# Layer norm statistics moved to ScalarE and one step ahead, and the end of the softplus moved from GpSimd to VectorE, in a fused attention and expert layer

## The chip, the core and the metric

One Trainium2 chip, of which the kernel uses one core. A core has TensorE (PE, matrix products and transposes into PSUM), VectorE (DVE), ScalarE (ACT), GpSimd (POOL) and SyncE (SP, here only a queue of DMA issues). Each runs its own list of instructions in order, and the lists meet only through semaphores. The metric is the time of one execution in microseconds (us), the median of several runs.

## The reference, cut to what matters

The input x has 16 sequences of 512 tokens of 128 features, float32. Two blocks follow each other, both of the form x + layernorm(block(layernorm(x))):

```python
x = x + _layernorm(attn(_layernorm(x)))     # linear attention, 16 heads of 8
x = x + _layernorm(ffn(_layernorm(x)))      # 8 experts, the best 2 of each token

q, k = softplus(x @ Wq.T + bq), softplus(x @ Wk.T + bk);  v = x @ Wv.T + bv
kv  = cumsum(k[..., None] * v[..., None, :]);  k1 = cumsum(k)       # over the tokens
out = einsum(q, kv) / sum(q * k1)           # then out @ Wo.T + bo
```

So every token needs three means and variances in the first half: that of x (call it E), that of the attention's output (A), and that of the residual sum x1 (R), which feeds the gate and the experts. A fourth one at the very end is untouched here.

## The kernel before, in words

**Two halves.** The first half (0 to about 340 us) is a software pipeline over the 16 sequences in 18 steps. The second half (to about 640 us) runs 71 tiles of 256 gathered rows through the experts, and the last 20 us combine and store. Only leftovers of the first half (`beside`, for the last three sequences) run among the first tiles of the second.

**The pipeline.** In step i the stage with lag n works on sequence i - n (`OFFSETS`): E (lag 0) normalises x and transposes it; F (1) makes q, k, v and the softplus, and transposes q and k back; M (2) makes the running sums; O (3) transposes the attention's output and projects it; W and Q (4) make A's statistics and the residual; R (5) normalises the residual, makes the gate's logits and the choice of experts; S (6) scatters rows by indirect DMA. `run_steps` writes steps 0 to 7 and 16 to 17 out and runs 8 to 15 in a loop of two steps a turn. The order on each engine is that of its `step` function, written by hand.

**M, the core of a step.** A sequence has 4 chunks of 128 tokens. For chunk c, GpSimd's `outer_product` makes k times v (128x1024); TensorE's `prefix(at, c)` sums it over the tokens with a triangular matrix into two banks `kv_ps`, and adds the state so far; VectorE multiplies by q (`kv_product(at, c, 0)` and `(at, c, 1)`, one a bank), masks the new state (`keep_state`, for c below 3) and reduces (`summed`). `prefix(at, c)` with c over 0 needs the state that `keep_state(at, c - 1)` wrote. TensorE's `logits_of(R)`, behind the third state in its list, waits for it too:

```python
pe.wait_ge(state_sb, M[0] * (NT - 1) + NT - 1)
logits_of(R)
```

Behind it come `attention_transposed(O)`, `prefix(at, 3)`, the transposes of the normalised x (E), `projection(O)`, `ranks(R)`, and then the next step's q and k products and `prefix(at, 0)`. I call VectorE's second product of chunk 0 "the chunk 0 product", and its write of the third state "the third state".

**Statistics before.** For E, ScalarE sums x at the start of the step, and squares it about its mean behind the softplus (both with `accum_out`); `guess` is a logarithm and an exponential that give a first inverse root, and VectorE refines it with six small instructions on 4 columns (`newton_apart("e", ...)`), between its chunk 2 instructions. A's squares come from ScalarE (`squares_of`). R's statistics are four BN_STATS (`tile_sums`) and four BN_AGGR (`means`) on VectorE. A of this step and R of the step before share one `guess` and one refinement of 8 columns (`refine`).

**Softplus before.** ScalarE makes |z|, relu(z), exp and ln(1 + exp(-|z|)); GpSimd adds the last two (128x1024), between its products of chunks 2 and 3; then TensorE transposes (`soft_sum`).

Of the kernel before, what the change touches and what calls it, by code (L numbers as in the profile page):

```python
# [25 lines left out]
P = 128  # L26
# [23 lines left out]
OFFSETS = dict(E=0, F=1, M=2, O=3, Q=4, W=4, R=5, S=6)  # L50
# [19 lines left out]
def build(nc, x, params, w1, wexp, pad, out):  # L70
# [6 lines left out]
    with ExitStack() as ctx:  # L77
# [133 lines left out]
        apart, apart_late = ([bank[:, a + k * 2 * NT:a + (k + 1) * 2 * NT] for k in range(3)]  # L211
# [20 lines left out]
        lnexp = {k: sem(f"lnexp_{k}") for k in ("e", "ar", "c")}  # L232
        newton = {k: sem(f"newton_{k}") for k in ("e", "ar", "c")}
# [52 lines left out]
        def run_steps(eng, step, between={}):  # L286
# [6 lines left out]
            with eng.Fori(4, B // 2) as t:  # L293
                for u in range(2):
                    step(stages(2 * t + u, t, u))
            if B - 1 in between:
                between[B - 1]()
            for i in range(B, STEPS):
# [31 lines left out]
        def _(sp):  # L330
# [94 lines left out]
        def guess(act, key, j, p=0):  # L425

            if key == "ar":
                wait(act, stat["a"], (min(j + 1, B) if isinstance(j, int) else j + 1) * NT)
                wait(act, stat["r"], j * 2 * NT)
            elif key == "e":  # L430
                act.wait_ge(stat["e"], j * 9 + 9)
# [3 lines left out]
            var, scale = {"e": (e_squares[:], 1 / D), "ar": (mv["ar"][:, :, 1], 1.0), "c": (var_c[p][:], 1.0)}[key]  # L435
# [4 lines left out]

        def tile_sums(v, key, c, tile):
            v.bn_stats(st[key][:, c, :], tile).then_inc(stat[key], 1)

        def means(v, key, j, *read):
            hold(v, (stat[key], j * 2 * NT + NT), *read)
            for c in range(NT):
                v.bn_aggr(mv[key][:, c, :], st[key][:, c, :]).then_inc(stat[key], 1)

        def newton_part(v, key, j, part):

            a = nw[key]

            var, n, mean, sign = (e_squares[:], D, e_shift[:], 1.0) if key == "e" else (
                mv[key][:, :, 1], 1, mv[key][:, :, 0], -1.0)
            if part == 0:
                v.wait_ge(lnexp[key], j * 2 + 2)
                v.scalar_tensor_tensor(a[:, 2, :], var, n * EPS, a[:, 1, :], ALU.add, ALU.mult
                                       ).then_inc(newton[key], 1)
            elif part == 1:
                v.wait_ge(newton[key], j * 4 + 1)  # L460
                v.scalar_tensor_tensor(a[:, 3, :], a[:, 2, :], -0.5 / n, a[:, 1, :], ALU.mult, ALU.mult
                                       ).then_inc(newton[key], 1)
            elif part == 2:
                v.wait_ge(newton[key], j * 4 + 2)
                v.scalar_tensor_tensor(a[:, 4, :], a[:, 3, :], 1.5, a[:, 1, :], ALU.add, ALU.mult
                                       ).then_inc(newton[key], 1)
            else:
# [1057 lines left out]
```

## Time and profile before

| | |
|---|---|
| median of 3 runs | 664.93 us (664.79 to 666.2) |
| the profiled execution, its own time | 664.84 us |
| its span, first to last instruction | 662.9 us |
| busy, share of the span | PE 84%, DVE 79%, ACT 67%, POOL 68% |
| mean granted TensorE clock | 0.954 of full speed |

The shares are over both halves, and the halves differ: in the first 340 us VectorE is above 90% busy and TensorE at about the same, and in the second TensorE alone is. The change touches the first half, so what counts is one step of it: the busy time there, and who waits for whom between two equal points of two steps. A span of 20 us holds one step.

### The profile page before, as it was taken

The page shows a single profiled execution, that of the slowest core. Times are in us where ns is not written, and L with a number is a line of the kernel's source. Part 1 is how long each engine was busy: PE and PEld are TensorE (multiplying, and loading weights), DVE is VectorE, ACT ScalarE, POOL GpSimd, SP SyncE. Part 2 cuts the span into 40 slices and gives each one's busy share as a digit, 9 for nine tenths or more (in the row PEclk, how much of TensorE's full clock was granted, in tenths as well). Part 3 has the DMA queues.
Part 4 walks back from the last instruction along what each step waited for, and adds up shares of the span by engine and source line. Part 5 has one row for each costly group of instructions (what it writes and reads, how often), then busy time and mean ns, then how long its engine had stood idle before and what let it go on. Part 6 is the DMA issues. An engine that isn't in the chain of part 4 may idle for free. (4 is left out here: it accounts for less than half of the span.)

```text
span 662.9 us, 16280 instructions
## 1 busy us (share of the span) xinstructions
PE 556.6 (84%) x3990; PEld 450.1 (68%) x3991; DVE 522.9 (79%) x1808; ACT 447.3 (67%) x1377; POOL 452.7 (68%) x356
## 2 busy tenths in 40 slices
PE   7789888899888989889879999989999999993000
PEld 6555555556555556556569999989999999993000
DVE  3898999999999999999995666685655555553898
ACT  7888777887777877776245875545555555552885
POOL 0488557998888888888866677777776666663000
PEclk9899999999999999999999999999999999997555
DMA  8200111212222022211042233324332222223785
GB/s 354 74 16 1 48 49 61 68 35 81 72 76 72 28 73 76 76 52 58 32 144 66 78 100 90 87 76 139 110 89 73 73 69 61 76 69 89 240 283 162
DMA packets 53043, 59.25 MB, mean 89 GB/s; under 512 B 7388, under 2 KB 42337, under 8 KB 52736
## 3 DMA queue, kind: packets, MB, share of 16 engines
q1 hardware_dynamic: 44352, 41.60, 20.7%
q0 software_dynamic: 8640, 17.06, 7.8%
q8 instruction: 21, 0.34, 0.2%
q14 instruction: 30, 0.25, 0.1%
HBM read 31.98 MB, written 23.37 MB: 83 GB/s over the span
## 5 line engine op out<-in xcount | busy, mean ns | idle before, releaser
L1466 POOL DMA_INDIRECT ychoice<-f_abs,dest x142 | 154.4, 1087 | 68.2 <-issue 46.0
L1419 POOL DMA_INDIRECT bucket<-rows,slot x128 | 126.4, 988 | 35.9 <-issue 31.4
L1408 POOL TENSOR_TENSOR kv<-qk,vx 128x1024 f32<-128x1024 f32 x64 | 125.7, 1965 | 25.2 <-PE kv_ps L722 14.5
L722 PE MATMUL kv_ps<-kv,par 128*128 128x512 f32 x256 | 120.8, 593 | 0.5 <-DVE o L1183 0.4
L1023 DVE TENSOR_REDUCE num<-prod 128x144 f32<-128x1152 f32 (+1 forms) x64 | 93.2, 1456 | 0.5
L988 DVE TENSOR_TENSOR prod<-kv_ps,qk 128x512 f32<-128x512 f32 x128 | 83.0, 680 | 4.2 <-PE kv_ps L722 3.6
L612 ACT ACTIVATE xgT_hi<-xv_ps 128x256 fp32r<-128x256 f32 x71 | 27.2, 383 | 82.6 <-PE xv_ps L804 82.6
L1308 DVE TENSOR_TENSOR f_abs<-small,prod 128x256 f32<-128x256 f32 x71 | 30.1, 423 | 51.8 <-PE small L902 51.5
L902 PE MATMUL small<-W,f_exp 128*128 x576 | 70.1, 274 | 0.7 <-DVE f_abs L1308 0.7
L902 PE MATMUL small<-W,f_ln 128*128 x560 | 68.1, 274 | 0.0
L902 PEld LDWEIGHTS small<-W,f_exp 128*128 128x128 f32 x576 | 67.3, 191 | 0.9 <-issue 0.9
L902 PEld LDWEIGHTS small<-W,f_ln 128*128 128x128 f32 x560 | 65.5, 191 | 0.0
L722 PEld LDWEIGHTS kv_ps<-kv,par 128*128 128x128 f32 x256 | 44.0, 190 | 31.1 <-issue 30.5
L631 ACT ACTIVATE f_exp<-qk_ps,prod 128x256 f32<-128x256 f32 x144 | 56.4, 474 | 10.4 <-PE qk_ps L892 10.4
L631 ACT ACTIVATE f_ln<-kv_ps,prod 128x256 f32<-128x256 f32 x140 | 54.9, 475 | 10.1 <-PE kv_ps L892 10.1
L1431 POOL TENSOR_TENSOR qkT<-f_ln,f_relu 128x1024 f32<-128x1024 f32 x16 | 37.7, 2356 | 24.2 <-ACT f_ln L556 24.0
L1111 DVE CAST we<-w_parts 128x1024 fp32r x71 | 50.9, 717 | 2.0 <-PE kv_ps L892 0.3
L1107 DVE COPY prod<-W 128x134 f32 x71 | 17.6, 247 | 39.8 <-DVE f_abs L1308 28.0
L890 PE MATMUL qk_ps<-xgT_lo,we 128*128 128x256 f32 x144 | 43.5, 302 | 0.0
L890 PE MATMUL kv_ps<-xgT_lo,we 128*128 128x256 f32 x140 | 42.3, 302 | 0.0
L892 PE MATMUL qk_ps<-xgT_hi,we 128*128 128x256 f32 x144 | 40.7, 282 | 0.0
L891 PE MATMUL qk_ps<-xgT_hi,we 128*128 128x256 f32 x144 | 40.7, 282 | 0.0
(219 smaller groups left out, 1420.3 us busy)
## 6 DMA issues: line engine op xcount, KB each, us to landing
xe<-bucket SPq DMA_DIRECT2D x36, 132.0 KB
xn<-bucket SPq DMA_DIRECT2D x35, 132.0 KB
xe<-in_x SPq DMA_DIRECT2D x16, 256.0 KB, 3.3
xr<-in_x SPq DMA_DIRECT2D x16, 256.0 KB, 3.2
x_all<-x SPq DMA_DIRECT2D x16, 256.0 KB, 2.4
qkT<-ychoice SPq DMA_DIRECT2D x16, 256.0 KB, 3.2
out<-rows SPq DMA_DIRECT2D x16, 256.0 KB, 2.7
W<-in_wexp SPq DMA_DIRECT2D x1, 2584.0 KB, 11.3
```

The lines of the kernel that those rows point to most:

```text
L631: act.activation(hid[p][:, f, :], h_ps(p, f), ACT.Gelu_apprx_tanh, bias=we[q][:, B1_AT + f:B1_AT + f + 1]).then_inc(h_done, 1)
L722: pe.matmul(kv_ps[k][:], tri_s, kv[c % 2][:, k * 512:(k + 1) * 512], start=True, stop=True).then_inc(cum, 1)
L890: pe.matmul(h_ps(p, f), w_hi, xgT_lo[p][:], start=True, stop=False)
L891: pe.matmul(h_ps(p, f), w_lo, xgT_hi[p][:], start=False, stop=False)
L892: pe.matmul(h_ps(p, f), w_hi, xgT_hi[p][:], start=False, stop=True).then_inc(h_mm, 1)
L902: m = pe.matmul(y_ps[:, k * D:(k + 1) * D], hid[p][:, f, k * P:(k + 1) * P], w2, start=(f == 0), stop=(f == FC - 1))
L988: v.tensor_tensor(prod[c % 2][:, hs, 0:DH, 0:DH], kv_ps[k][:].rearrange("p (h e d) -> p h e d", h=8, d=DH), qk[p][:, c, 0:D].rearrange("p ...
L1023: v.tensor_reduce(num[:, c], prod[c % 2][:, :, :, 0:parts], AX, ALU.add).then_inc(m_red, 1)
L1111: v.tensor_copy(we1[q % 2][:], w1_parts[:, bass.ds(e, 1), :, :].rearrange("p a k f -> p (a k f)")).then_inc(we_done, 1)
L1408: gp.tensor_tensor(kv[c % 2][:].rearrange("p (h e d) -> p h e d", h=H, d=DH), qk[p][:, c, D:2 * D].rearrange("p (h d) -> p h d", h=H)[:, : ...
L1419: gp.indirect_dma_start(out=bucket, out_offset=bass.IndirectOffsetOnAxis(ap=slot[p][:, n:n + 1], axis=0), in_=rows[p][:, n // 2, :], in_of ...
L1466: gp.indirect_dma_start(out=ychoice, out_offset=bass.IndirectOffsetOnAxis(ap=dest[q][:, k:k + 1], axis=0), in_=yv[q][:, k, :], in_offset=N ...
```

## The change

1. A new stage D (lag -1): ScalarE's `x_statistics` makes sum, mean and squares of sequence i + 1 at the end of step i, and keeps the negative means in `shift_all`. SP's load of x follows it. Since `x_statistics((0, 0, 0))` stands before the first step, step 0 holds the statistics of sequence 0 and 1.
2. `x1_squares`: ScalarE squares x1 about the mean of x (which is also the mean of x1, since the normalised output has mean zero), in place of BN_STATS and BN_AGGR on VectorE.
3. One `guess` and one `refine` of 12 columns (A, E, R) in each step, where those of A and R stood. VectorE's `newton_apart("e", ...)` is gone from its chunk 2.
4. ScalarE normalises x right behind the softplus; TensorE transposes it ahead of `prefix(at, 3)`.
5. `soft_plus` on VectorE, behind the residual, in place of GpSimd's addition.
6. The loop of `run_steps` ends at step 13; steps 14 and 15 are written out.

```diff
 def step(at):                                    # ScalarE
+    n = E_[0] if E_ else W_[0] + OFFSETS["W"]
-    if E_:
-        ... sums of xe, e_shift
     if W_:
         squares_of(W_)
     if F:
         ... f_abs, f_relu
-    if W_:
-        guess(act, "ar", W_[0])
+    guess(act, "aer", n)
     if F:
         ... f_exp, f_ln, vx
+    act.wait_ge(newton["aer"], n * 6 + 6)
     if E_:
-        ... squares of xe about e_shift
-        guess(act, "e", j)
-    if W_:
-        act.wait_ge(newton["ar"], W_[0] * 6 + 6)
+        normalise(E_AT, ...)
     if R:
         rows_of(R)
         rows_copy(R)
     ... qk copies (F), attention_copy (O)
     if E_:
-        normalise("e", 0, ...)
         ... xnT copy
+    if R:
+        keep_top(R)
+    if D_:
+        x_statistics(D_)
+    if Q:
+        x1_squares(Q)
```
```diff
+def x_statistics(at):
+    j, p, r = at
+    act.wait_ge(xe_in[p], r * 16 + 16)
+    wait(act, xnT_mm, j - 1)
+    for c in range(NT):
+        act.activation(xn[p][:, c, :], xe[p][:, c, :], ACT.Copy, accum_out=e_sum[:, c:c + 1]
+                       ).then_inc(stat["e"], 1)
+    act.wait_ge(stat["e"], j * 9 + 4)
+    act.activation(shift[:, E_AT:E_AT + NT], e_sum[:], ACT.Copy, scale=-1 / D).then_inc(stat["e"], 1)
+    act.wait_ge(stat["e"], j * 9 + 5)
+    act.activation(shift_all[:, bass.ds(tile_of(act, j), NT)], shift[:, E_AT:E_AT + NT], ACT.Copy)
+    for c in range(NT):
+        act.activation(xn[p][:, c, :], xe[p][:, c, :], ACT.Square, ...
+def x1_squares(at):
+    act.wait_ge(x1_done, j * NT + NT)
+    ... shift of the sequence from shift_all, then four Square with accum_out on x1
+x_statistics((0, 0, 0))
 run_steps(act, step, {0: bias_leading, 1: lambda: w1_leading(0), 2: lambda: w1_leading(1)})
```
```diff
 def step(at):                                    # VectorE
     ...
     k1_product(at, 1)
-    if W_:
-        refine(W_[0])
+    refine(E_[0] if E_ else W_[0] + OFFSETS["W"])
     ...
     if Q:
         residual(Q)
+    if F:
+        soft_plus(F)
     k1_product(at, 2)
-    if E_:
-        newton_apart("e", E_[0], e_squares[:], e_shift[:], 1.0, D, NT)
     ...
-    ... tile_sums and means of x1
+def soft_plus(at):
+    j, p, r = at
+    hold(v, (soft_a, j * 6 + 6), (qkt_mm, j - 1), (cum, (j - 1) * NT * 2))
+    v.tensor_tensor(qkT[p][:], f_ln[:], f_relu[:], ALU.add).then_inc(soft_sum, 1)
```

On VectorE, a step written out in the middle of the pipeline; before, from the residual to the third state (`x1` is the residual's tile, `nw_e` the inverse roots of x):

```order
L1034 SCALAR_TENSOR_TENSOR x11<-out_ps,nw_ar,xr1 128x128 x3
L972 TENSOR_TENSOR prod0<-small,qk1 128x16x8 [waits m_red,k1_mm]
L998 COPY small<-nw_e 128x4 [waits lnexp_e]
L1000 SCALAR_TENSOR_TENSOR small<-e_squares,small 128x4 [waits newton_e]
L1001 SCALAR_TENSOR_TENSOR nw_e<-e_shift,small 128x4
L1003 SCALAR_TENSOR_TENSOR small<-small,nw_e 128x4 [waits newton_e]
L1005 SCALAR_TENSOR_TENSOR nw_e<-small,nw_e 128x4 [waits newton_e]
L1006 SCALAR_TENSOR_TENSOR nw_e<-small,nw_e 128x4
L978 COPY prod0<-small 128x144
L988 TENSOR_TENSOR prod0<-kv_ps0,qk1 128x8x8x8 [waits cum]
L988 TENSOR_TENSOR prod0<-kv_ps1,qk1 128x8x8x8 [waits cum]
L1013 TENSOR_TENSOR state0<-st_ps,par 128x144 [waits state_mm]
```

The same place on VectorE in the changed kernel:

```order
L1012 SCALAR_TENSOR_TENSOR x10<-out_ps,nw_aer,xr0 128x128 x3
L265 ISA
L1018 TENSOR_TENSOR qkT1<-f_ln,f_relu 128x1024 [waits qkt_mm,cum,soft_a,consts_in]
L951 REGISTER_ALU
L953 TENSOR_TENSOR prod0<-small,qk1 128x16x8 [waits m_red,k1_mm]
L959 COPY prod0<-small 128x144
L968 ISA
L969 TENSOR_TENSOR prod0<-kv_ps0,qk1 128x8x8x8 [waits cum]
L968 REGISTER_ALU
L969 TENSOR_TENSOR prod0<-kv_ps1,qk1 128x8x8x8 [waits cum]
L993 REGISTER_ALU
L994 TENSOR_TENSOR state0<-st_ps,par 128x144 [waits state_mm]
```

Six instructions of 4 columns have left this stretch, and one of 1024 columns has come in; the third state stands behind both.

On TensorE, behind the third state, before:

```order
L745 MATMUL st_ps<-par,xn2T 128x8 [waits x2T_sb,state_sb]
L745 MATMUL st_ps<-par,xn2T 128x8 x3
L765 MATMUL out_ps<-par,o 128x128 [waits x1_done,o_done]
L765 MATMUL out_ps<-par,o 128x128 x3
L710 MATMUL small<-qk,par 128x128 [waits m_prod]
L713 MATMUL small<-state,qkT 128x144 [waits state_sb]
L722 MATMUL kv_ps<-kv,par 128x512 [waits m_prod,outer]
L722 MATMUL kv_ps<-kv,par 128x512 [waits m_prod]
L867 MATMUL xv_ps<-par,xn 128x128 [waits v_sb,xn_done]
L867 MATMUL xv_ps<-par,xn 128x128 x3
L772 MATMUL out_ps<-bias_lo,ones_r 128x512 [waits oT_sb]
```

The same place on TensorE in the changed kernel:

```order
L725 MATMUL st_ps<-par,xn2T 128x8 [waits x2T_sb,state_sb]
L725 MATMUL st_ps<-par,xn2T 128x8 x3
L745 MATMUL out_ps<-par,o 128x128 [waits x1_done,o_done]
L745 MATMUL out_ps<-par,o 128x128 x3
L842 MATMUL xv_ps<-par,xn 128x128 [waits v_sb,xn_done]
L842 MATMUL xv_ps<-par,xn 128x128 x3
L690 MATMUL small<-qk,par 128x128 [waits m_prod]
L693 MATMUL small<-state,qkT 128x144 [waits state_sb]
L702 MATMUL kv_ps<-kv,par 128x512 [waits m_prod,outer]
L702 MATMUL kv_ps<-kv,par 128x512 [waits m_prod]
L752 MATMUL out_ps<-bias_lo,ones_r 128x512 [waits oT_sb]
```

The four transposes of x (xn) moved from behind the products of chunk 3 to ahead of them; both places are behind the third state.

On ScalarE, the end of step 0 before (ones_r and bias_hi are `bias_leading`, which VectorE's `bias_rest` and, behind it, its sums over the expert weights wait for):

```order
L595 ACTIVATE xnT<-xv_ps 128x512 [waits xnT_mm]
L479 ACTIVATE ones_r<-ones_row 1x128 [waits bias_mm]
L480 ACTIVATE bias_hi<-st_ps 1x512
L533 ACTIVATE xn,e_sum<-xe 128x128 [waits newton_e,xe_in1]
L533 ACTIVATE xn,e_sum<-xe 128x128 x3
L536 ACTIVATE e_shift<-e_sum 128x4 [waits stat_e]
L545 ACTIVATE f_abs<-qk_ps,par 128x512 [waits qk_mm]
```

The same place on ScalarE in the changed kernel:

```order
L567 ACTIVATE xnT<-xv_ps 128x512 [waits xnT_mm]
L464 ACTIVATE xn,e_sum<-xe 128x128 [waits xe_in1]
L464 ACTIVATE xn,e_sum<-xe 128x128 x3
L467 ACTIVATE shift<-e_sum 128x4 [waits stat_e]
L469 ACTIVATE shift_all<-shift 128x4 [waits stat_e]
L471 ACTIVATE xn,sq_sum<-xe,shift 128x128 x4
L444 ACTIVATE ones_r<-ones_row 1x128 [waits bias_mm]
L445 ACTIVATE bias_hi<-st_ps 1x512
L530 ACTIVATE f_abs<-qk_ps,par 128x512 [waits qk_mm]
```

All statistics of sequence 1 now stand ahead of `bias_leading`.

## Rows read from the trace of the kernel before

**Rows 1.** Busy time by engine in one step of the loop (step 9)

```profile
160.98:181.20 20.22, 18.28 (x101) 11.76 (x100) 19.62 (x69) 16.14 (x52) 17.97 (x14) 1.00 0.22 67
```

**Rows 2.** Timeline of VectorE, steps 6 and 7 (start us, length, instruction)

```profile
101.40 0.69 DVE L988 TENSOR_TENSOR prod<-kv_ps,qk 128x512 f32<-128x512 f32 x1 [0.17 <-PE kv_ps L722]
...
107.50 1.11 DVE L1034 SCALAR_TENSOR_TENSOR x<-out_ps,nw_ar,xr 128x128 f32<-128x128 f32 x4
108.53 0.28 DVE L972 TENSOR_TENSOR prod<-small,qk 128x128 f32<-128x128 f32 x1
...
109.47 0.41 DVE L978 COPY prod<-small 128x144 f32<-128x144 f32 x1
...
110.92 0.29 DVE L1013 TENSOR_TENSOR state<-st_ps,par 128x144 f32<-128x144 f32 x1
...
112.54 0.86 DVE L442 BATCH_NORM_STATS2 st_r<-x 128x6 f32<-128x128 f32 x4
...
121.58 0.69 DVE L988 TENSOR_TENSOR prod<-kv_ps,qk 128x512 f32<-128x512 f32 x1 [0.17 <-PE kv_ps L722]
...
123.86 0.16 DVE L998 COPY small<-nw_ar 128x8 f32<-128x8 f32 x1
```

**Rows 3.** Timeline of TensorE behind the third state, step 6

```profile
111.27 1.06 PE L745 MATMUL st_ps<-par,xn2T 128*128 128x8 f32 x8 [1.00 <-DVE state L1013]
...
113.12 1.88 PE L722 MATMUL kv_ps<-kv,par 128*128 128x512 f32 x4
...
115.04 0.66 PE L867 MATMUL xv_ps<-par,xn 128*128 128x128 f32 x4
```

**Rows 4.** Timeline of VectorE and GpSimd: long and two-input VectorE instructions

```profile
26.12 1.22 DVE L1207 SCALAR_TENSOR_TENSOR W<-out_ps,W 128x1024 f32<-128x1024 f32 x1
...
99.78 0.22 DVE L1071 TENSOR_TENSOR psel<-hot,pos 128x64 f32<-128x64 f32 x1
...
321.05 1.97 POOL L1408 TENSOR_TENSOR kv<-qk,vx 128x1024 f32<-128x1024 f32 x1
...
322.43 0.69 DVE L1071 TENSOR_TENSOR psel<-hot,pos 128x64 f32<-128x64 f32 x1
```

**Rows 5.** Timeline of VectorE: the third state of steps 2, 3, 5, 8, 15, 16

```profile
38.22 0.29 DVE L1013 TENSOR_TENSOR state<-st_ps,par 128x144 f32<-128x144 f32 x1
...
54.22 0.29 DVE L1013 TENSOR_TENSOR state<-st_ps,par 128x144 f32<-128x144 f32 x1
...
90.74 0.29 DVE L1013 TENSOR_TENSOR state<-st_ps,par 128x144 f32<-128x144 f32 x1
...
151.27 0.30 DVE L1013 TENSOR_TENSOR state<-st_ps,par 128x144 f32<-128x144 f32 x1
...
293.70 0.29 DVE L1013 TENSOR_TENSOR state<-st_ps,par 128x144 f32<-128x144 f32 x1
...
313.13 0.30 DVE L1013 TENSOR_TENSOR state<-st_ps,par 128x144 f32<-128x144 f32 x1
```

**Rows 6.** Timeline of ScalarE, step 6

```profile
112.85 0.60 ACT L517 ACTIVATE oT<-out_ps 128x512 f32<-128x512 f32 x1 [1.47 <-PE out_ps L765]
...
119.64 1.26 ACT L545 ACTIVATE f_abs<-qk_ps,par 128x512 f32<-128x512 f32 x2 [0.88 <-PE qk_ps L818]
```

**Rows 7.** Timeline of ScalarE and VectorE, steps 0 to 2

```profile
3.78 0.31 ACT L533 ACTIVATE xn<-xe 128x128 f32<-128x128 f32 x1 [1.77 <-DMA xe<-in_x]
...
5.33 0.40 ACT L566 ACTIVATE xn<-xe,e_shift 128x128 f32<-128x128 f32 x1
...
7.00 0.30 ACT L436 ACTIVATE nw_e<-e_squares,eps_t 128x4 f32<-128x4 f32 x1
...
13.54 4.43 DVE L1197 TENSOR_REDUCE out_ps<-W 128x32 f32<-128x4096 f32 x1 [0.73 <-DMA W<-in_wexp]
...
28.96 1.25 ACT L545 ACTIVATE f_abs<-qk_ps,par 128x512 f32<-128x512 f32 x2
29.88 0.69 DVE L988 TENSOR_TENSOR prod<-kv_ps,qk 128x512 f32<-128x512 f32 x1 [0.17 <-PE kv_ps L722]
```

More of the change, by code:

```diff
@@ L210, in build @@
         ex_ps, off_ps, end_ps = xv_ps[0:1, 8:8 + FULL], xv_ps[0:1, 8 + FULL:8 + 2 * FULL], xv_ps[0:1, 96:96 + E]
-        apart, apart_late = ([bank[:, a + k * 2 * NT:a + (k + 1) * 2 * NT] for k in range(3)]
+        apart, apart_late = ([bank[:, a + k * 3 * NT:a + (k + 1) * 3 * NT] for k in range(3)]
                              for bank, a in ((small, D + HV), (st_ps, HV + 2 * NT * E + E)))
@@ L292, in run_steps @@
                     between[i]()
-            with eng.Fori(4, B // 2) as t:
+            with eng.Fori(4, B // 2 - 1) as t:
                 for u in range(2):
                     step(stages(2 * t + u, t, u))
-            if B - 1 in between:
-                between[B - 1]()
-            for i in range(B, STEPS):
+            for i in range(B - 2, STEPS):
                 step(stages(i, i // 2, i % 2))
@@ L425, in guess @@
         def guess(act, key, j, p=0):
[L427 to L431, printed above, removed]
+            if key == "aer":
+                whole = isinstance(j, int)
+                for name, count in (("a", j - 3), ("e", j + 1), ("r", j - 4)):
+                    wait(act, stat[name], (max(0, min(count, B)) if whole else count) * (9 if name == "e" else NT + (name == "r")))
             else:
@@ L438, in guess @@
             act.activation(nw[key][:, 1, :], nw[key][:, 0, :], ACT.Exp, scale=-0.5).then_inc(lnexp[key], 1)
[L441 to L467, printed above, removed]
-                v.wait_ge(newton[key], j * 4 + 3)
-                v.scalar_tensor_tensor(a[:, 5, :], mean, sign, a[:, 4, :], ALU.mult, ALU.mult
-                                       ).then_inc(newton[key], 1)
         @block.scalar
@@ L615, in _ @@
             squares_of(late(B - 2))
[L616 removed]
+            guess(act, "aer", B - 2 + OFFSETS["W"])
             act.preload_act_table(ACT.Gelu_apprx_tanh)
@@ L938, in _ @@
         def _(v):
+            v.memset(sq_sum[:], 0.0)
+            v.memset(shift[:], 0.0)
             v.memset(eps_t[:], EPS).then_inc(init, 1)
@@ L1119, in step @@
             def step(at):
-                E_, M, O, Q, W_, R = (at.get(k) for k in "EMOQWR")
+                E_, F, M, O, Q, W_, R = (at.get(k) for k in "EFMOQWR")
                 final = M and isinstance(M[0], int) and M[0] == B - 1
@@ L1276, in probabilities @@
                                 ).then_inc(probs, 1)
-            def x1_sums(j):
-                v.wait_ge(x1_done, j * NT + NT)
-                for c in range(NT):
-                    tile_sums(v, "r", c, x1[j % 2][:, c, :])
-                means(v, "r", j)
             def largest_of(j):
```

143 lines of the change are left out of this document (59 added, 84 removed).

## Prediction

> **What bounds the kernel now.** I read the page first (VectorE and TensorE both above 90% busy over the first 340 us), then the busy time of single steps, then the timelines of VectorE, TensorE, ScalarE and GpSimd through one step. In a step of the loop VectorE is busy 19.62 of 20.22 us and TensorE 18.28 [rows 1], so either could seem to set it. The timelines decide. VectorE's chunk 0 product waits for TensorE in each step (0.17 us shown), and TensorE's logits wait 1.00 us for VectorE's third state [rows 2, 3]. So one chain runs through both: from the chunk 0 product at 101.40 to the third state at 110.92 on VectorE (9.52 us), then from there to the next chunk 0 product at 121.58 through TensorE's list (10.66 us). Together 20.18, and that is the step. In the loop the third states are 142.43 us apart for seven steps, 20.35 each [rows 5]; the 0.17 more I read as waits with computed values. Whatever stands on VectorE between chunk 0 and the third state is paid in full; whatever VectorE sheds behind the third state falls into a wait for TensorE at the next chunk 0 product.
>
> **The change, part by part.**
>
> *VectorE, ahead of the third state.* The refinement for x goes: k1's product to the copy behind it takes 0.94 us with it (108.53 to 109.47); the product alone is 0.28 long and overlaps, so I give it 0.20. That saves 0.74 [rows 2]. The softplus comes in: 1024 columns. No VectorE addition of two SBUF tensors of that width is in the trace; the nearest row is a three-operand instruction of 128x1024 in 1.22 us [rows 4]. An instruction starts some 0.09 before its predecessor's end, so 1.13 net. Bounds: 1.05 and 1.3. Widening the other refinement from 8 to 12 columns costs nothing visible (fixed cost dominates instructions of 0.16 us). Net +0.39 a step.
>
> *VectorE, behind the third state.* Four BN_STATS (0.86 long together, [rows 2]) and four BN_AGGR go; for the latter I estimate 0.15, as they partly covered a wait of VectorE on its own result. VectorE's own list gets shorter by 0.6 in sum (0.86 + 0.15 + 0.74 - 1.13), but this part is behind the point that TensorE waits for. I cost it at nothing: the cover is VectorE's wait for the next chunk 0 product, which grows by it.
>
> *TensorE.* The same instructions in another order. The transposes of x came at 115.04, 1.92 us behind the start of chunk 3's products, whose 1.88 us otherwise let the next start at about 1.72: ScalarE's normalised x arrived just then [rows 3]. That gap of 0.20 goes, since x is now normalised half a step earlier. Net -0.20 a step. Chunk 3's products come later by the transposes' 0.66 [rows 3] at most, which VectorE's slack behind the third state takes.
>
> *GpSimd.* It was busy 17.97 of 20.22 [rows 1] and loses one addition a step. TensorE never waited for its products in these steps (its waits there are for the third state and, once, ScalarE's x), so no gain.
>
> *ScalarE.* Squares of x1 with their shift are new. Four squares with their sums take 1.67 (5.33 to 7.00 [rows 7]), plus a copied shift of about 0.25; the copy into `shift_all` 0.12; one `guess` of 0.5 goes. Net +1.5 on 16.14 busy [rows 1]. Does it reach the path? From the third state (111.21 when it ends) ScalarE copies oT 1.64 later [rows 6]. New: oT and xnT copies to +2.64, top_all to +2.86, statistics of x (3.22 [rows 7]) to +6.04, x1's to +7.95, A's squares to +8.97. Then |z| starts, against +8.43 before (119.64 [rows 6]) and against TensorE's q and k at +8.2. `guess` is done at about +11.85. VectorE wants it 2.28 behind its chunk 0 product (121.58 to 123.86 [rows 2]), at +12.4. It is in time by 0.5 us. The cover is thin; if it goes, each further 0.1 on ScalarE costs 0.1 a step.
>
> *The softplus for TensorE.* It is done at chunk 0's product +8.3 (the residual, at +6.1 before it and 1.03 long [rows 2]), where the transposes of q and k follow, still 1.9 ahead of the third state; ScalarE's copy of them ends at about the third state, as GpSimd's next product needs. Hidden.
>
> *Steady sum.* +0.39 - 0.20 = +0.19 for a written-out step (20.37), +0.10 on average in the loop (there VectorE's gap at the branch bounds every other step before, and is hidden after), +0.04 for steps 14 and 15, now written out. Three, five and two of them: +1.15.
>
> *Step 16* has F but no E. Before it had no refinement for x to lose: its third state came 19.43 behind the one before [rows 5]. It takes the softplus whole, +1.13 - 0.20 = +0.93. Step 17 has no F; I give it nothing.
>
> *The start.* This is the largest term. ScalarE now does all statistics of sequence 1 (3.2) ahead of `bias_leading`. VectorE's sums over the expert weights wait for that and began at 13.54, 0.73 after the bias part, for the weights [rows 7]: so they begin 2.46 later, at 16.0, and end at 21.5. Before, this was beside the path, because GpSimd made the first softplus. Now `soft_plus` for sequence 0 stands behind these sums on VectorE: refinement and softplus to 23.4, against about 20.5. The transposes, xnT of sequence 1 and so on move by +2.9 (I take the granted clock there as before). Then ScalarE does 3.2 of statistics ahead of step 2's |z|, against 1.4 before: |z| at 28.96 + 2.9 + 1.8 = 33.7. Its `guess` is done 2.75 later, 36.4. The chunk 0 product of step 2 is at 29.88 + 2.8 = 32.7, wants `guess` at 35.0 and waits 1.4. In steps 2 and 3 VectorE had no refinement at chunk 1 (`W_` is empty); it now has one always, so the stretch to the third state grows by 0.76 - 0.74 + 1.13 = 1.15. The third state of step 2 moves from 38.22 to 38.22 + 2.8 + 1.4 + 1.15 - 0.3 (an earlier wait that this replaces) = 43.3, that is +5.1. Over steps 3 to 5 the softplus adds (1.15, then 0.39 twice) and TensorE gives back more: without logits in these steps the moved transposes leave the path whole, 0.6 to 0.8 a step, and 1.1 out of step 2, where VectorE's list bounds. Net -0.4, so +4.7 at step 5 (90.74 [rows 5] becomes 95.4).
>
> *Behind the pipeline* the experts' half moves as a block; ScalarE's two late `x1_squares` lie in its waits for gathered rows.
>
> **Sum:** 4.7 + 1.15 + 0.93 = 6.8 on the profiled execution's 664.84, which is 0.09 below the median: 671.7. I say 671.5.
>
> **The rivals.**
>
> *A. VectorE's list sets the step.* For it: 19.62 busy of 20.22 [rows 1]. Then each of ten steps is 0.6 shorter and the two that leave the loop save its 0.17 too: -6.3, against +4.7 at the start and nothing at step 16: 663.2, 0.25% faster. It decides if TensorE's stretch can shrink by over 0.39 + 0.5 a step, as the two waits per step speak against [rows 2, 3]. Chance 0.18, with anything else that makes it faster.
>
> *B. GpSimd and VectorE get in each other's way.* A two-input VectorE instruction that started at 322.43, within GpSimd's product of 321.05 to 323.02, took 0.69 us where another took 0.22, ending just behind it [rows 4]. If each softplus met a product of 1.97 so, 15 steps would add up to 1.97 each, on average half: 671.5 + 15 = 686. Against it: by the walk above GpSimd's product of chunk 3 ends at chunk 0 +5.3, and the softplus starts at +7.1, while it issues scatters. Chance 0.06. The Trainium skill, "SBUF — State Buffer", section "SBUF: two separate sides", says that GpSimd and a VectorE instruction with two SBUF inputs lock a shared pair of ports for a whole instruction; by that rule, and the row agrees, a meeting costs the rest of the product.
>
> *C. ScalarE becomes the bound.* Its cover of 0.5 is worked out from starts of single instructions. If its new work costs 1.0 more than I think, the guess is 0.5 late: +0.5 in 11 steps, 677. For it: five new waits on its own results. Chance 0.17.
>
> *D. The start is absorbed.* If the first steps catch up (VectorE's expert sums still hidden), the start costs 1 and not 4.7: 667.8. It needs slack in steps 3 to 5; their third states were 18.3 apart (54.22 to 90.74 [rows 5]) against 20.2 later, since they have less work, but on the same chain. Chance 0.12.
>
> **How the numbers follow.** The forecast has 0.47. Faster by over 0.2% (about 1.3 us, what this kernel's measurement can tell from no change) 0.18; within it 0.10, from A and D in part; slower 0.72. The range reaches down to D and to the upper part of A, and up to C: 664.0 to 677.0. It leaves out B and the lower half of A.
>
> **What would show it.** Right: the chunk 0 product waits longer for TensorE (0.6 to 1.0 us, against 0.17); third states 20.4 apart; logits of TensorE still wait for the third state; softplus on VectorE 1.2 us long; the expert sums at 16.0; the third state of step 2 near 43. Wrong: steps of 19.7 and less with VectorE idle nowhere (A), a softplus of over 1.5 us (B), the refinement waiting for `guess` in steps 6 to 15 (C), a third state of step 5 at under 93 (D). The thinnest step of the argument is ScalarE's walk, the next the start, where five engines' lists were put together by hand.

## The result

The changed kernel takes 670.45 us (median of 13 runs, 667.83 to 673.12), the kernel before on the same chip 665.03 (13 runs): a ratio of 1.0066 with a 95% interval of 1.0050 to 1.0082. It is 5.4 us slower. Its profiled execution took 670.32 us, with a span of 668.5, 5.6 more than before.

The first part of its page (busy time with the share of the span, and instructions):

```profile
PE 558.0 (83%) x3990; PEld 451.9 (68%) x3991; DVE 517.9 (77%) x1625; ACT 469.6 (70%) x1513; POOL 420.4 (63%) x340
```

VectorE and GpSimd are busy less than before (79% and 68%), and yet the kernel is slower. One step of the loop, busy time by engine, the line that answers to [rows 1]:

```profile
178.72:199.05 20.33, 18.10 (x101) 11.61 (x100) 19.42 (x56) 17.25 (x60) 15.86 (x12) 1.00 0.20 63
```

VectorE's timeline, steps 6 and 7, which answers to [rows 2]:

```profile
116.71 0.30 DVE L994 TENSOR_TENSOR state<-st_ps,par 128x144 f32<-128x144 f32 x1
...
126.26 0.69 DVE L969 TENSOR_TENSOR prod<-kv_ps,qk 128x512 f32<-128x512 f32 x1 [0.55 <-PE kv_ps L702]
127.12 0.69 DVE L969 TENSOR_TENSOR prod<-kv_ps,qk 128x512 f32<-128x512 f32 x1 [0.17 <-PE kv_ps L702]
...
129.40 0.16 DVE L979 COPY small<-nw_aer 128x12 f32<-128x12 f32 x1
...
134.28 1.21 DVE L1018 TENSOR_TENSOR qkT<-f_ln,f_relu 128x1024 f32<-128x1024 f32 x1
...
137.05 0.29 DVE L994 TENSOR_TENSOR state<-st_ps,par 128x144 f32<-128x144 f32 x1
```

From the chunk 0 product (127.12) to the third state (137.05) are 9.93 us, against 9.52 before; from there to the next chunk 0 product, at 147.45, are 10.40, against 10.66. VectorE waits 0.55 us more, at chunk 0's first product. The logits on TensorE and |z| on ScalarE, in answer to [rows 3, 6]:

```profile
117.06 1.06 PE L725 MATMUL st_ps<-par,xn2T 128*128 128x8 f32 x8 [0.76 <-DVE state L994]
118.45 0.60 PE L842 MATMUL xv_ps<-par,xn 128*128 128x128 f32 x4
125.91 1.28 ACT L530 ACTIVATE f_abs<-qk_ps,par 128x512 f32<-128x512 f32 x2
128.57 0.21 ACT L434 ACTIVATE nw_aer<-nw_aer 128x12 f32<-128x12 f32 x1
```

`guess` ends at 128.78 and VectorE wants it at 129.40: in time by 0.6 us. Third states of steps 2, 5, 15, 16 and 17, in answer to [rows 5]:

```profile
43.68 0.29 DVE L994 TENSOR_TENSOR state<-st_ps,par 128x144 f32<-128x144 f32 x1
...
96.38 0.29 DVE L994 TENSOR_TENSOR state<-st_ps,par 128x144 f32<-128x144 f32 x1
...
300.22 0.29 DVE L994 TENSOR_TENSOR state<-st_ps,par 128x144 f32<-128x144 f32 x1
...
322.19 0.30 DVE L994 TENSOR_TENSOR state<-st_ps,par 128x144 f32<-128x144 f32 x1
...
341.25 0.28 DVE L994 TENSOR_TENSOR state<-st_ps,par 128x144 f32<-128x144 f32 x1
```

So 5.64 of the loss stands at step 5 (96.38 - 90.74), 6.52 at step 15, 7.63 at step 17 (333.62 before). The start, timelines of VectorE, TensorE and ScalarE, in answer to [rows 7]:

```profile
16.04 4.41 DVE L1171 TENSOR_REDUCE out_ps<-W 128x32 f32<-128x4096 f32 x1
...
22.26 1.21 DVE L1018 TENSOR_TENSOR qkT<-f_ln,f_relu 128x1024 f32<-128x1024 f32 x1
23.53 1.97 PE L824 MATMUL qk_ps<-par,qkT 128*128 128x128 f32 x8 [6.37 <-DVE qkT L1018]
...
37.05 0.17 DVE L979 COPY small<-nw_aer 128x12 f32<-128x12 f32 x1 [1.36 <-ACT nw_aer L434]
```

TensorE waits 6.37 us for the first softplus; its granted clock falls within this wait and is still low when the transposes run. Busy time by engine at the start and about step 15, with the granted clock third from the end of each line:

```profile
21.00:29.00 8.00, 5.15 (x36) 4.85 (x36) 7.93 (x17) 3.02 (x7) 2.23 (x2) 0.57 0.22 64
...
301.00:305.00 4.00, 4.00 (x20) 3.62 (x20) 3.01 (x19) 2.00 (x7) 3.53 (x3) 0.57 0.06 20
```

The kernel before, the same:

```profile
21.00:25.00 4.00, 3.86 (x34) 3.55 (x32) 3.97 (x11) 2.61 (x6) 2.13 (x2) 0.57 0.21 61
25.00:29.00 4.00, 3.31 (x12) 1.65 (x10) 2.63 (x5) 3.71 (x12) 1.74 (x1) 1.00 0.44 131
```

In rows of 1 us each the clock is at 0.50 or between it and 1.00 there. Each such stretch is 3.4 us at half clock (1.2 of 2.4 GHz), which is 1.7 us of full speed. Between 18 and 600 us the profiled execution of before has one, that of the changed kernel three: two on end at the start, one behind the third state of step 15. (Behind some 605 us, where TensorE has hardly any work left, the clock is low in every kernel; the counts here and below don't include that.)

### The profile page after: what moved, and what is told of

Read it like the earlier page. It is cut to its first block and busy times, and to the rows that moved or that the text cites. A ratio compares the mean times of both kernels' runs of the same rounds, so it can differ in the third digit from the quotient of the medians.

```text
span 668.5 us, 15983 instructions
## 1 busy us (share of the span) xinstructions
PE 558.0 (83%) x3990; PEld 451.9 (68%) x3991; DVE 517.9 (77%) x1625; ACT 469.6 (70%) x1513; POOL 420.4 (63%) x340
## 5 line engine op out<-in xcount | busy, mean ns | idle before, releaser
L1428 POOL DMA_INDIRECT ychoice<-f_abs,dest x142 | 157.4, 1109 | 65.0 <-issue 52.4
L1387 POOL DMA_INDIRECT bucket<-rows,slot x128 | 128.5, 1004 | 35.0 <-issue 32.7
L871 PE MATMUL kv_ps<-xgT_hi,we 128*128 128x256 f32 x140 | 39.5, 282 | 0.0
```

The source lines that it names most:

```text
L871: pe.matmul(h_ps(p, f), w_lo, xgT_hi[p][:], start=False, stop=False)
L1387: gp.indirect_dma_start(out=bucket, out_offset=bass.IndirectOffsetOnAxis(ap=slot[p][:, n:n + 1], axis=0), in_=rows[p][:, n // 2, :], in_of ...
L1428: gp.indirect_dma_start(out=ychoice, out_offset=bass.IndirectOffsetOnAxis(ap=dest[q][:, k:k + 1], axis=0), in_=yv[q][:, k, :], in_offset=N ...
```

## The experiments

Twelve kernels ran, in four groups, each beside the kernel before (its medians there were 665.3, 666.1, 666.0 and 665.8). Landmarks of each profiled execution: third states (us), how far apart they are in mid pipeline, half-clock stretches from 18 to 600 us, and the ratio of times.

| kernel | step 2 | step 5 | step 17 | apart | stretches | median, us | ratio to before |
|---|---|---|---|---|---|---|---|
| before | 38.22 | 90.74 | 333.62 | 20.18, 20.35 | 1 | 665.0 | |
| changed | 43.68 | 96.38 | 341.25 | 20.33, 20.42 | 3 | 670.45 | 1.0066 |
| 1 softplus alone | 40.32 | 95.72 | 359.86 | 21.3, 22.74 by turns | 9 | 689.96 | 1.0355 |
| 2 softplus on GpSimd | 41.59 | 92.01 | 333.69 | 20.1 (19.4 to 20.8) | 3 | 664.54 | 0.9983 |
| 3 bias first | 41.73 | 94.44 | 339.33 | 20.34, 20.42 | 4 | 670.23 | 1.0070 |
| 4 x transposes late | 43.58 | 100.26 | 359.45 | 21.9, 22.1 | 10 | 689.25 | 1.0349 |
| 5 softplus alone, filled | 38.89 | 94.27 | 348.77 | 21.3, 21.45 | 1 | 681.02 | 1.0217 |
| 6 start filled | 41.26 | 93.97 | 338.85 | 20.33, 20.42 | 1 | 668.61 | 1.0030 |
| 7 softplus split | 44.16 | 96.60 | 335.07 | 19.83, 20.0 | 3 | 663.96 | 0.9959 |
| 8 dead statistics | 44.24 | 97.28 | 342.53 | 20.35, 20.6 | 3 | 674.44 | 1.0117 |
| 9 split, start mended | 43.50 | 95.38 | 333.40 | 19.82, 19.95 | 2 | 663.51 | 0.9956 |
| 10 split at 704 | 43.68 | 95.76 | 334.71 | 19.9, 20.1 | 3 | 665.85 | 1.0001 |
| 11 as 9, filled | 43.15 | 95.01 | 332.94 | 19.81, 19.95 | 1 | 663.49 | 0.9967 |
| 12 combined | 40.74 | 93.27 | 331.21 | 19.82, 19.95 | 1 | 660.54 | 0.9917 |

**1. The softplus alone.** To the kernel before:

```diff
+    if F:
+        soft_plus(F)                 # VectorE, behind residual(Q)
-    gp.tensor_tensor(qkT[p][:], f_ln[:], f_relu[:], ALU.add)   # GpSimd
```

> The kernel before, with one part of the change alone: the 128x1024 addition that ends the softplus goes from GpSimd to VectorE, behind the residual; statistics and transposes of x stay as they were. Theory (a chain through VectorE's stretch from the chunk 0 product to the third state and TensorE's stretch behind it sets the step): the addition is paid whole in every step in which q and k are made, about 1.13 us in 15 or 16 steps, +17 us, so about 682 us, third states 21.3 apart. At the start nothing, since here bias_leading stands early. Rival (VectorE's own list sets the step, 19.6 busy of 20.2): also +1.13 less the 0.6 of idle time, about +8, 673. Rival (port contention with GpSimd's products): an addition of well over 1.22 us, and 690 or more.

It was slower than every theory but contention, and that is excluded: the addition takes 1.22 us as forecast. Busy time by engine between third states of this kernel:

```profile
95.72:118.46 22.74, 19.93 (x100) 12.69 (x100) 20.81 (x70) 15.92 (x51) 10.91 (x7) 0.92 0.13 35
118.46:139.76 21.30, 18.46 (x100) 11.74 (x100) 20.63 (x70) 15.92 (x51) 15.82 (x12) 1.00 0.22 68
```

A written-out step at full clock is 21.30: 20.18 and 1.12 (forecast 1.13). Every second one has a clock of 0.92 and 1.44 us more (1.3 in the loop). TensorE's wait for the third state has grown from 1.00 to 1.50 us in this kernel, and behind it the clock halves; its products of chunk 3 then take 3.15 us for 1.88:

```profile
96.07 1.06 PE L745 MATMUL st_ps<-par,xn2T 128*128 128x8 f32 x8 [1.50 <-DVE state L1013]
...
98.34 3.15 PE L722 MATMUL kv_ps<-kv,par 128*128 128x512 f32 x4
```

**5. The same, with TensorE kept busy** in that wait:

```diff
+    if R and M and F and not final:      # TensorE, ahead of the wait for the third state
+        wait(pe, v_sb, F[0] + 1)
+        idle_products(xv_ps, 4)          # 16 small products that nothing reads
```

> The kernel of the first experiment (the softplus addition alone moved to VectorE), with 16 products of a constant more on TensorE in each step, ahead of its wait for the third state (about 1 us of work in a wait of 1.50 us; their result is used by nothing). Theory: the 23 us by which that kernel was slower are 1.13 us a step of longer chain, and the rest TensorE's granted clock, which fell to half eight times for 3.4 us each (steps of 22.74 and 21.3 us by turns); TensorE kept busy in its wait keeps its clock, all steps are 21.3, and the time is 678 to 681. Rival (the long steps are a wait on another engine, and the clock only goes with them): 689 to 692, or above for the added work.

681.02 against 689.96: adding work to TensorE made the kernel 9 us faster. Its steps:

```profile
115.57 0.30 DVE L1016 TENSOR_TENSOR state<-st_ps,par 128x144 f32<-128x144 f32 x1
...
136.87 0.30 DVE L1016 TENSOR_TENSOR state<-st_ps,par 128x144 f32<-128x144 f32 x1
...
158.17 0.29 DVE L1016 TENSOR_TENSOR state<-st_ps,par 128x144 f32<-128x144 f32 x1
```

They are 21.30 apart (21.4 to 21.5 in the loop), none is lengthened as before, and no half-clock stretch is left in the pipeline. So the addition costs 1.12 a step on the chain, 15 us in all, and the rest of the 24.7 us, over a third, was the clock. The Trainium skill, "TensorE: Matmul & The Clock Gate", section "HAM oscillation — how this bites in real kernels", tells of a kernel whose TensorE falls back to the low clock in wait after wait: its waits are for DMAs, 3 to 5 us each. This trace shows the same fall and rise in every second step, 1.3 to 1.4 us lost each time, but behind waits of only 1.50 us.

**2. The softplus back on GpSimd**, in the changed kernel. The diff of experiment 1 the other way round.

> The changed kernel, with the softplus addition back on GpSimd, between its products of chunks 2 and 3. All the rest of the change stays. Theory: VectorE's part of the chain loses 1.13 us a step (20.34 becomes 19.2), but GpSimd's own list, 17.25 busy in a step of 20.3 with the waits at its products, gets 2 us longer and may become the next bound at some 20; then the step is about 20.0 and the kernel 663 to 666. If GpSimd's list isn't a bound, steps are 19.2 apart and the kernel is at 652 to 656. Rival (VectorE's list as a whole already bounds the changed kernel): its list loses 1.2 and the step as much, 652. Rival (the moved statistics cost the time, not the addition): the time stays at 669 to 671. The start gets back its early transposes of q and k of sequence 0 in every case, about 2 to 3 us, which is in these figures.

664.54. VectorE's chain doesn't set these steps: the logits at 172.44 us wait only 0.26 for the third state, and GpSimd has hardly a gap. Its timeline through a part of one step:

```profile
199.31 0.95 POOL L1385 DMA_INDIRECT bucket<-rows,slot  x1 [0.30 <-issue]
200.28 1.97 POOL L1374 TENSOR_TENSOR kv<-qk,vx 128x1024 f32<-128x1024 f32 x1
202.42 1.01 POOL L1385 DMA_INDIRECT bucket<-rows,slot  x1 [0.17 <-issue]
203.73 0.96 POOL L1385 DMA_INDIRECT bucket<-rows,slot  x1 [0.30 <-issue]
204.72 1.97 POOL L1374 TENSOR_TENSOR kv<-qk,vx 128x1024 f32<-128x1024 f32 x1
206.97 2.36 POOL L1397 TENSOR_TENSOR qkT<-f_ln,f_relu 128x1024 f32<-128x1024 f32 x1 [0.29 <-ACT f_ln L540]
```

With the gaps for issuing scatters, which the busy time leaves out, its list allows no step under 20.03 (its products at 154.51 and 174.54 lie that far apart, with nothing between them but work and issuing). So the change without its softplus part shortens the chain by some 0.9 us a step (0.74 and 0.20 in the prediction's terms; as an estimate, 20.33 less 1.12 is 19.2), but GpSimd's list lets only 0.1 to 0.2 of it through, and with the softplus on VectorE the chain is longer than it was.

GpSimd and VectorE also get in each other's way here, though not at the softplus. Two short VectorE instructions with two SBUF inputs behind the third state, `hot` and `psel`, take 0.22 us alone; in this kernel `hot` takes 1.0 to 2.1 and `psel` 0.6 to 0.7 in nearly every step, and both end just behind a product of GpSimd. GpSimd's product, then VectorE:

```profile
194.59 1.97 POOL L1374 TENSOR_TENSOR kv<-qk,vx 128x1024 f32<-128x1024 f32 x1
...
195.65 1.00 DVE L1038 TENSOR_TENSOR hot<-par,topi 128x64 f32<-128x64 f32 x1
...
201.75 0.59 DVE L1054 TENSOR_TENSOR psel<-hot,pos 128x64 f32<-128x64 f32 x1
```

The second product is the one at 200.28 above. VectorE's list is so filled up too; GpSimd's alone would hold the step at 20.03. Of what this kernel gains on the changed one, 4.37 us stand at step 5 already, which is the start, and 3.19 come in the twelve steps behind it, 1.64 of them the clock of step 16.

**3. `bias_leading` first.** In the changed kernel:

```diff
+    if E_ and isinstance(E_[0], int) and E_[0] == 0:
+        bias_leading()               # ScalarE, step 0, ahead of x_statistics(D_)
```

> The changed kernel, with ScalarE's bias_leading (ones_r and bias_hi) ahead of the statistics of sequence 1 in step 0, where it stood before the change. Nothing else is moved. Theory (VectorE's sums over the expert weights wait for it, and the first softplus stands behind them on VectorE): these sums begin at about 13.6 and not at 16.0, the third state of step 2 comes 1.9 to 2.4 us sooner, and all behind it with it: about 668.4 against 670.5. Rival (ScalarE's statistics ahead of the |z| of step 2, or TensorE's low clock there, set the start): the third states stay where they are, 670.5.

The first half did what the theory said (1.95 us sooner from step 2 to step 17), and the time did not move. The gain goes between the third state of step 17 and the experts' first tile. The stretch 353 to 358 of this kernel, and of the changed kernel, by engine:

```profile
353.00:358.00 5.00, 5.00 (x32) 5.00 (x31) 1.04 (x5) 3.77 (x14) 3.10 (x4) 0.66 0.31 91
```

```profile
353.00:358.00 5.00, 3.57 (x31) 3.60 (x32) 2.75 (x9) 3.92 (x14) 3.78 (x5) 1.00 0.36 120
```

A half-clock stretch lies here that the changed kernel's execution does not have, and the first expert result that VectorE adds comes at 357.79 against 358.09. In the profiled executions that takes up 1.6 of the 1.9. The mean clock of the seven executions was 0.945 to 0.950, that of the changed kernel's 0.946 to 0.953. Where the stretch fell in the six without a profile isn't known.

**6. The start filled.** In the changed kernel:

```diff
     if filling:
-        idle_products(kv_ps[1], 12)
+        idle_products(kv_ps[1], 34)      # TensorE, ahead of its wait for the first softplus
```

> The changed kernel, with 88 products of a constant more on TensorE at the start, in its wait of 6.37 us for the first softplus (it had 48 there already; their result is used by nothing). The rest is untouched. Theory: at the start the changed kernel's clock was at half between 21 and 29 us, before between 21 and 25, since TensorE waits longer for the softplus; if it stays at full, the transposes of q and k (1.97 us long) and the products behind them take 1.0 us each less, and the third state of step 2 comes at 41.5 to 42.5 and not at 43.68: about 669. Rival (ScalarE's statistics ahead of the |z| of step 2 set the start and take up what TensorE gains): third state of step 2 at 43.4 or later, 670.5.

The start holds its clock, and the transposes of q and k take 1.09 us for 1.97. Busy time by engine and TensorE's row:

```profile
21.00:29.00 8.00, 5.85 (x60) 4.47 (x58) 7.93 (x17) 5.38 (x20) 3.27 (x2) 1.00 0.23 67
```

```profile
23.37 1.09 PE L824 MATMUL qk_ps<-par,qkT 128*128 128x128 f32 x8 [1.46 <-DVE qkT L1018]
```

The third state of step 2 comes 2.42 sooner. Step 16 of this kernel, without a low clock, is 20.33 long.

**4. The transposes of x late.** In the changed kernel, the block of four transposes back behind `prefix(at, 3)`.

> The changed kernel, with the four transposes of the normalised x back behind the products of chunk 3 on TensorE, where they stood before the change. Theory (ScalarE's walk has a cover of 0.5 us ahead of the refinement): its copy of the transposed x comes 1.9 us later, with the statistics, the squares and |z| behind it, so guess is 1.4 us late in each step: the refinement on VectorE waits for it, steps are 21.6 to 21.7 apart, and the time is 685 to 688. Rival (ScalarE has more cover than that): steps of 20.3 to 20.5 and 669 to 673, with no wait of the refinement.

The refinement on VectorE waits for ScalarE's guess, as it does in none of the changed kernel's steps in mid pipeline:

```profile
158.27 0.17 DVE L979 COPY small<-nw_aer 128x12 f32<-128x12 f32 x1 [1.42 <-ACT nw_aer L434]
```

ScalarE is the bound once it is 1.9 us later, so its cover in the changed kernel is the thin one that was read from its timeline. The steps are 1.6 longer, 0.3 more than said. That isn't the clock: it is low in seven of the steps, but those from the third state of step 5 on take 21.85 to 22.11 us with it and 21.90 to 22.11 without. Where ScalarE sets the step, half-clock stretches of TensorE cost nothing.

**8. Dead statistics.** In the changed kernel, on VectorE behind the third state:

```diff
+    for c in range(NT):
+        v.bn_stats(dead[:, c, :], x1[Q[1]][:, c, :]).then_inc(dead_done, 1)
+    ... largest(R)
+    for c in range(NT):
+        v.bn_aggr(dead_mv[:, c, :], dead[:, c, :]).then_inc(dead_done, 1)
```

> The changed kernel, with four BN_STATS and four BN_AGGR on x1 put back on VectorE behind the third state, into tiles that nothing reads (about 1.0 us a step). Theory (what VectorE does behind the third state falls into its wait for TensorE at the next chunk 0 product, 0.55 to 0.72 us in the changed kernel): the wait goes first, so nothing to +0.4 us a step, 670 to 675. Rival (VectorE's list as a whole sets the step): +1.0 us in each of 13 steps, 683 or more.

1.0 us of work a step gives steps of 20.33 to 20.38 where they are written out and 20.6 on average in the loop (20.42 in the changed kernel). The third states of steps 5 and 15 are 1.0 us farther apart than in the changed kernel, not 10. VectorE's busy time isn't the bound in these ten steps. It is in step 17: 20.07 us for 19.06, so there the work is paid whole. The time is 3.4 us above the changed kernel's by the two ratios; besides these two terms, 0.36 stand at step 5, and the rest is open.

**7. The softplus split.** In the changed kernel:

```diff
-    v.tensor_tensor(qkT[p][:], f_ln[:], f_relu[:], ALU.add)              # VectorE
+    v.tensor_tensor(qkT[p][:, S:], f_ln[:, S:], f_relu[:, S:], ALU.add)
+    gp.tensor_tensor(qkT[p][:, 0:S], f_ln[:, 0:S], f_relu[:, 0:S], ALU.add)   # GpSimd, ahead of chunk 3
-    pe.wait_ge(soft_sum, j + 1)
+    pe.wait_ge(soft_sum, 2 * j + 2)
```

> The changed kernel, with the softplus addition cut in two: columns 0 to 511 on GpSimd (between its products of chunks 2 and 3), 512 to 1023 on VectorE (behind the residual). Theory: VectorE's half costs 0.65 us and not 1.2, so the chain is 0.5 to 0.6 us a step shorter (steps of 19.75), GpSimd's list takes 1 us more on 17.25 and stays below it: 15 steps give 8 us, about 662. Rival (GpSimd's list or port contention bounds here too, as with the whole addition on GpSimd, where steps were 20.1): 665 to 668. Rival (the addition isn't on the path): 670.5.

Steps of 19.82: VectorE's half takes 0.71 us for 1.21. It is 0.4% faster than the kernel before (0.2 to 0.6%), and so faster than the changed one.

**9 to 11. A better start, and another cut.** The ninth is the seventh with `bias_leading` first and, for sequence 0, both halves on GpSimd; the tenth cuts at column 704 and not 512; the eleventh has `idle_products(kv_ps[1], 24)` for 12.

> The changed kernel with the split softplus of the seventh experiment, and two things at the start: bias_leading ahead of the statistics of sequence 1, as in the third, and the first softplus (sequence 0) wholly on GpSimd, in two halves, so that it doesn't stand behind VectorE's sums over the expert weights. Theory: the start was 5.6 us late at step 5 in the changed kernel; 1.9 of it was the order of bias_leading and up to 2.9 the first softplus, so the third state of step 2 comes at about 39.5 to 40.5 (43.68 in the changed kernel) and the kernel takes 659 to 661, less than the 664.0 of the split alone. Rival (the start is then set by ScalarE's 3.2 us of statistics ahead of the |z| of step 2, with no gain from the first softplus): third state at 42, 662.

> As the ninth, with 704 of the 1024 columns on GpSimd and 320 on VectorE. Theory: VectorE's part was 0.71 us for 512 columns and 1.22 for 1024, so 320 take about 0.52 and the chain is 0.19 us a step shorter (19.6), 2 to 3 us in all; GpSimd's part takes about 1.67 (1.27 for 512, 2.36 for 1024), and its list, which bound at 20.1 a step with 2.36, comes to 19.5: just below. Rival (GpSimd's products set the step already with 1.67): no gain or a loss of up to 2 us against the ninth.

> As the ninth, with 48 products of a constant more on TensorE in its wait for the first softplus. Theory (TensorE's clock falls to half behind that wait, for 3.4 us each time): one fall fewer at the start, 1.5 to 2 us less than the ninth. Rival: the start there is set by ScalarE or VectorE, and nothing changes.

The ninth missed: its third state of step 2 came at 43.50, not 40, and its time was 663.51, not 659 to 661. GpSimd gets ln(1 + exp) only at 20.27 (before at 18.12), since ScalarE has the statistics of sequence 1 ahead of the |z| of sequence 0 in its list, and then takes 2.5 us for both halves where VectorE takes 1.2:

```profile
20.27 1.26 POOL L1401 TENSOR_TENSOR qkT<-f_ln,f_relu 128x512 f32<-128x512 f32 x1 [19.84 <-ACT f_ln L540]
21.50 1.26 POOL L1403 TENSOR_TENSOR qkT<-f_ln,f_relu 128x512 f32<-128x512 f32 x1
22.81 1.97 PE L826 MATMUL qk_ps<-par,qkT 128*128 128x128 f32 x8 [5.70 <-POOL qkT L1403]
```

The tenth came out by its rival, with no gain and 2.3 us more than the ninth: steps 7 and 8 take 19.90 and 19.98 us, where the ninth has 19.81 and 19.85, and the loop's 19.9 to 20.3. But it isn't GpSimd's list that sets them, since GpSimd waits in it for ScalarE. VectorE has no wait from the third state at 135.33 to its chunk 0 products at 145.53, and `hot` and `psel` are long there, ending just behind GpSimd's products of 137.20 (1.97 long) and 142.89 (1.97):

```profile
138.37 0.89 DVE L1040 TENSOR_TENSOR hot<-par,topi 128x64 f32<-128x64 f32 x1
...
144.26 0.69 DVE L1056 TENSOR_TENSOR psel<-hot,pos 128x64 f32<-128x64 f32 x1
...
149.54 1.68 POOL L1401 TENSOR_TENSOR qkT<-f_ln,f_relu 128x704 f32<-128x704 f32 x1 [0.26 <-ACT f_ln L540]
```

In the ninth `hot` takes 0.2 to 0.4 us in all but two steps. So what the cut won ahead of the third state went behind it. The eleventh kept one of two half-clock stretches away, but won 0.35 us in the third states and not the 1.5 to 2 said; the time is that of the ninth (663.49 and 663.51).

**12. Combined**: the seventh, with the order of the third and `idle_products(kv_ps[1], 27)`.

> The changed kernel with three edits that each bettered it: the softplus split in halves in every step, the first too (seventh experiment); bias_leading ahead of the statistics of sequence 1 (third); 60 products of a constant more on TensorE in its wait for the first softplus (sixth; their result is used by nothing). Unlike the ninth, the second half of the first softplus stays on VectorE, which with the order of the third kernel is free at 20.3 us, just as ln(1 + exp) is done. Theory (the three gains at the start and in the steps add up in the third states): the third state of step 2 at 39.8 to 40.4, that of step 15 at 292.0 to 292.7, and 660 to 662 in all. Rival (a gain at the start is given back behind the pipeline, as in the third experiment, where TensorE's clock fell once more): first half as said, but 663 to 664 in all.

660.54, 0.83% faster than before (0.62 to 1.05%), and about 1.5% faster than the changed kernel by the two ratios. The third states came at 40.74 (step 2, 0.3 later than said) and 292.35 (step 15, as said).

## Why the prediction was right, and where it missed

**The chain.** Right. Experiment 1 at full clock and experiment 5 give 1.12 us a step for the softplus (forecast 1.13); experiment 8 shows that work behind the third state is free to within 0.1 us a step from step 6 to step 15. Rival A (VectorE's list) is out for these steps: it would have made experiment 8 longer by 1.0 in each. The chain ran close beside a third list, which the prediction took for slack: GpSimd's, busy 17.97 of 20.22 but with 20.03 us of work and issuing in a step of 20.18. The prediction's "no gain" from unloading it held, because the chain of the changed kernel is longer than either; experiment 2 shows that without the unloading the steps could not have gone under 20.03.

**The steady step.** Right in mechanism and nearly in size: VectorE's stretch grew by 0.41 (forecast 0.39), TensorE's shrank by 0.26 (0.20), so a written-out step is 20.33 for 20.37. From step 5 to step 15 it makes 0.88, forecast 1.15.

**Step 16.** The forecast 0.93 was right without the clock: 20.33 in experiment 6, from 19.43. The profiled execution took 21.97, since a half-clock stretch fell there.

**Step 17** was given nothing, and that was wrong: it shrank from 20.49 to 19.06. The step that failed is "I cost it at nothing", for VectorE's work behind the third state. Step 17 makes no q and k, so TensorE has less to do and VectorE's list itself leads to the next chunk 0 product. VectorE in the kernel before, behind its third state at 313.13 [rows 5]:

```profile
314.75 0.87 DVE L442 BATCH_NORM_STATS2 st_r<-x 128x6 f32<-128x128 f32 x4
...
318.08 1.27 DVE L988 TENSOR_TENSOR prod<-kv_ps,qk 128x512 f32<-128x512 f32 x2
...
323.74 1.28 DVE L988 TENSOR_TENSOR prod<-kv_ps,qk 128x512 f32<-128x512 f32 x2
```

and in the changed kernel, behind 322.19:

```profile
326.06 1.27 DVE L969 TENSOR_TENSOR prod<-kv_ps,qk 128x512 f32<-128x512 f32 x2
...
330.41 0.32 DVE L1054 TENSOR_TENSOR psel<-hot,pos 128x64 f32<-128x64 f32 x1
...
331.36 1.28 DVE L969 TENSOR_TENSOR prod<-kv_ps,qk 128x512 f32<-128x512 f32 x2
```

From the third state to the chunk 0 products are 10.61 us before and 9.17 now, which is the whole 1.44; the rest of the step is 9.88 and 9.89. Up to chunk 3's products 1.08 went, with BN_STATS and BN_AGGR; the rest is `psel`, 0.69 us beside GpSimd's product in the kernel before [rows 4] and 0.32 here. TensorE waits for VectorE in this step and never for GpSimd. Experiment 8, with the statistics back, has 1.01 more. Experiment 2, without them but with the softplus on GpSimd, has 20.73, since `hot` takes 1.45 us and `psel` 0.68 beside GpSimd's products.

**The start.** Its places were right (sums over the expert weights at 16.04, forecast 16.0; refinement of step 2 waits 1.36, forecast 1.4; third state of step 2 at 43.68, forecast 43.3), the size too small: +5.64 at step 5 for +4.7. The missed term is "I take the granted clock there as before". TensorE's wait was 6.37 us for 3.47, and a second half-clock stretch came with it. In the traces of all fourteen kernels a wait of 1.46 or 1.64 us at this place has no stretch, one of 2.41 to 3.47 has one, one of 4.39 to 6.38 two. Experiment 6 moves step 5 by 2.41 when both go, experiment 3 by 1.94 for the order of `bias_leading`. What the second stretch alone costs isn't shown: experiment 11, with one stretch fewer than experiment 9, won 0.37 at step 5.

**Behind the pipeline** I said that the experts' half moves as a block. It doesn't quite: of 7.63 us at step 17, 6.93 are left at the experts' first tile, 6.57 at the last, and 5.61 at the end. In the profiled executions of all twelve experiments too the last part, behind the experts' last tile, was 0.3 to 1.3 us shorter than in that of before, so I put the 0.96 there to that one execution of before; the hand-over's 0.70 stays open. In the profiled execution's terms the sum of 6.8 missed by +0.94 at the start, -0.27 in the steady steps, +1.61 at step 16 (the clock), -1.43 at step 17 and -2.02 behind it: 5.6. The errors had both signs, and the total is nearer than its parts: the low clock of step 16 and the gain of step 17 nearly cancel, and that is luck.

**Rivals B and C.** No addition of the changed kernel took over 1.22 us: GpSimd and VectorE never met there. They did meet at `psel`, which took 0.54 us in three steps of the loop, and at `hot` and `psel` in experiments 2 and 10, where it mattered. ScalarE had 0.6 us of cover (forecast 0.5), and experiment 4 shows what it costs once it is gone: 1.6 us a step. D is out with experiments 3 and 6: what the start loses arrives undiminished at step 17 (1.92 and 2.40 of 1.95 and 2.42).

## What to carry to other kernels

In a pipeline in which a chain crosses two engines, cost an edit by where it stands on the chain and not by the engine's busy share; here 1.0 us behind one write was free in ten steps, and 1.2 us ahead of it was paid in each. Look at the odd steps on their own: in the last one, with less on TensorE, the same 1.0 us was paid whole. Before calling an engine's busy share slack, walk its own list with the issue gaps in it: moving work off an engine pays only down to the next list, and a split (half and half here) can beat either place. Mind what the longer list of the other engine then lies beside: the cut at 704 lost its gain to two short instructions. And an edit that makes TensorE wait longer can cost more than the wait.

## What was not expected of the hardware

TensorE's clock fell in stretches of equal length: in all fourteen traces, each between 18 and 600 us is 3.4 us at half clock, or two on end. What one costs depends on what bounds there: 1.64 us in step 16 of the changed kernel, 1.3 to 1.4 in experiment 1, nothing in experiment 4. A wait of 1.50 us a step in place of 1.00 (experiment 1) brought one in every second step; 1 us of products that nothing reads, put into the wait, removed them all (experiment 5). At the start 5 us of such products did the same (experiment 6). The one at 301 us of the changed kernel stands behind a wait like that of all steps before (0.76 us), so why it fell there is open. Mean clock and time go together between executions of one kernel: a stretch is 1.7 us of full speed or 0.0026 of mean clock, and executions of the changed kernel with a clock of 0.953 took 667.8 to 669.1, with 0.950 670.3 to 671.3 and with 0.946 about 673.

GpSimd's addition of two operands took 1.27 us for 512 columns, 1.68 for 704 and 2.36 for 1024; VectorE's 0.48 for 320, 0.71 for 512 and 1.21 for 1024. A VectorE instruction of 0.22 us with two SBUF inputs took up to 2.1 where it started within a GpSimd product, and ended some 0.1 us behind it.
